# State-space loop: GpSimd multiplies 4 of 16 states by C instead of 5, VectorE 12 instead of 11

**Profile.** One profiled execution on the slowest core, in us unless ns is written; L12 is line 12 of the kernel. 1 busy time (PEld: TensorE's weight loads), 2 busy tenths in 40 slices (PEclk: granted clock), 3 DMA queues, 4 the chain that ended last, 5 costly groups with the idle time before them and its releaser, 6 DMA issues. The chain is left out here.

```text
span 4340.9 us, 47932 instructions
## 1 busy us (share of the span) xinstructions
PE 3687.4 (85%) x16250; PEld 2426.6 (56%) x16250; DVE 2674.0 (62%) x4154; ACT 1905.0 (44%) x2906; POOL 2173.2 (50%) x1142
## 2 busy tenths in 40 slices
PE   6999999975499996788888888888888867189999
PEld 3555555564466663455555555555555557176666
DVE  5444444447711113798899899998899996851111
ACT  3323333311121222777777777777777752022211
POOL 0000000000233331899999999999999980033332
PEclk8999999975599998888999899998899975569999
DMA  1000000033034443000000000000000005114443
GB/s 62 30 29 29 29 29 24 20 93 119 10 88 110 121 116 110 10 6 15 15 15 15 15 15 15 15 15 15 15 15 10 10 10 162 39 24 121 121 122 66
DMA packets 195571, 206.55 MB, mean 48 GB/s; under 512 B 37824, under 2 KB 182080, under 8 KB 195408
## 3 DMA queue, kind: packets, MB, share of 16 engines
q1 hardware_dynamic: 170832, 169.87, 12.7%
q0 software_dynamic: 24576, 34.62, 4.4%
HBM read 153.01 MB, written 51.45 MB: 47 GB/s over the span
## 5 line engine op out<-in xcount | busy, mean ns | idle before, releaser
L1415 POOL TENSOR_TENSOR b_hc<-b_du,b_b_all 128x1024 f32<-128x1024 f32 x512 | 1198.7, 2369 | 117.1 <-PE b_ps_y L1728 103.3
L1560 ACT ACTIVATE b_ps_a<-b_delta,b_a_log 128x512 f32<-128x512 f32 x1024 | 688.0, 690 | 255.5 <-DVE b_hc L1834 250.9
L1728 PEld LDWEIGHTS b_ps_y<-b_ident,b_hc 128*128 128x128 f32 x4096 | 546.6, 157 | 198.1 <-issue 88.1
L1834 DVE TENSOR_TENSOR_SCAN b_hc<-b_ps_a,b_carry,b_hc 128x512 f32<-128x512 f32 x512 | 624.5, 1266 | 44.5 <-ACT b_ps_a L1560 25.2
L1728 PE MATMUL b_ps_y<-b_ident,b_hc 128*128 128x128 f32 x4096 | 616.5, 301 | 32.8 <-POOL b_hc L1425 32.8
L1834 DVE TENSOR_TENSOR_SCAN b_hc<-b_ps_a,b_hc 128x512 f32<-128x512 f32 x512 | 607.8, 1215 | 50.6 <-ACT b_ps_a L1560 29.6
L1849 DVE TENSOR_TENSOR b_hc<-b_hc,b_ps_c 128x1024 f32<-128x1024 f32 x352 | 422.4, 1200 | 53.3 <-PE b_ps_c L1735 52.4
L228 POOL TENSOR_TENSOR a_sq<-a_hs 128x1024 f32<-128x1024 f32 x16 | 30.9, 1932 | 795.1 <-DVE a_hs L496 795.1
L1425 POOL TENSOR_TENSOR b_hc<-b_hc,b_c_some 128x1024 f32<-128x1024 f32 x160 | 379.0, 2369 | 7.2 <-DVE b_carry L1840 3.7
L360 PE MATMUL a_ring<-a_h,a_w_mlp 128*128 128x512 f32 x768 | 349.6, 617 | 0.0
L281 ACT ACTIVATE a_g<-a_ring,a_table 128x512 f32<-128x512 f32 x96 | 66.0, 687 | 467.6 <-PE a_ring L360 467.6
(11 more groups left out here) (386 smaller groups left out, 6004.7 us busy)
## 6 DMA issues: line engine op xcount, KB each, us to landing
f_w<-in_f_w SPq DMA_DIRECT2D x32, 1024.0 KB, 7.8
g_w<-in_f_w SPq DMA_DIRECT2D x32, 1024.0 KB, 7.7
b_xr<-x SPq DMA_DIRECT2D x17, 512.0 KB, 4.4
a_xt<-in_x SPq DMA_DIRECT2D x16, 512.0 KB, 4.0
a_xr<-in_x SPq DMA_DIRECT2D x16, 512.0 KB, 4.7
x<-a_yt SPq DMA_DIRECT2D x16, 512.0 KB, 3.2
f_xt<-x SPq DMA_DIRECT2D x16, 512.0 KB, 4.4
rows_tab<-f_xn SPq DMA_DIRECT2D x16, 512.0 KB, 3.2
```

What stands on the lines that cost most here:

```text
L1415: eng.tensor_tensor(hc[:, u % RING], du[:, Hu % 2, 2 * i:2 * i + 2], b_all[:, n].unsqueeze(1).broadcast_to([P, 2, CH]), ALU.mult).then_inc ...
L1560: eng.activation(ps_a[:, q % BANKS], delta[:, H % 2, 2 * i + j], ACT.Exp, scale=a_log[:, 2 * i + j, n:n + 1]).then_inc(a_ready, 1)
L1728: mm = eng.matmul(ps_y[:, t, j * P:j * P + P], hc[:, m % RING, j, t * P:t * P + P], ident[:, :], start=False, stop=m % NS == NS - 1, is_tr ...
L1834: eng.tensor_tensor_scan(h, ps_a[:, (2 * m + j) % BANKS], h, first, ALU.mult, ALU.add).then_inc(scanned, 1)
```

**Starting point.**

- median of 3 runs: 4341.23 us (4339.98 to 4346.04)
- profiled execution: 4342.63 us, span 4340.9 us, mean granted TensorE clock 0.874
- products delta·u·B (L1415) in 2000 to 3500 us: 423 (13.2 chunks of 32): 113.5 us per chunk
- busy in 3000 to 3500 us: GpSimd (POOL) 472.07, VectorE (DVE) 453.43, TensorE (PE) 431.95, ScalarE (ACT) 367.59 us of 500
- C product, mean of one, 2000 to 3500 us: GpSimd 2368 ns x132, VectorE 1200 ns x291
- GpSimd's wait for TensorE's sum, the ring being full, 2000 to 3500 us: 87.6 us in 55 waits

**Reference program.**

```python
x_conv = silu(_causal_dw_conv(x_in, conv_w, conv_b))
dt, Bm, Cm = jnp.split(x_conv @ W_x, [DT_RANK, DT_RANK + N_STATE], axis=-1)
delta = jax.nn.softplus(dt @ W_dt + b_dt)
dA  = jnp.exp(delta[..., None] * A)
dBu = delta[..., None] * Bm[:, :, None, :] * u[..., None]
def step(h, inp):
    dA_i, dBu_i, C_i = inp
    h = dA_i * h + dBu_i
    y = jnp.einsum('bdn,bn->bd', h, C_i)      # the "C products", summed over the states
    return (h, y)
```

**Patch.** The list of states whose C product GpSimd does goes from five to four, which are also placed otherwise; `c_some` has four rows instead of five, and the filling of the fifth row, in step 12 of each chunk, goes.

```diff
-    BY_POOL = (2, 5, 8, 11, 14)
+    BY_POOL = (2, 6, 10, 14)
     NP = len(BY_POOL)
...
-             12: (("c", 4, 1), ("project", 3, 0)), 13: (("convolve", 2, 1),), 15: (("convolve", 3, 0),),
+             12: (("project", 3, 0),), 13: (("convolve", 2, 1),), 15: (("convolve", 3, 0),),
```

**After the run.** The kernel now needs 0.72% more time.

| | before | after |
|---|---|---|
| median | 4341.18 us (4339.98 to 4346.04, 4 runs) | 4372.76 us (4371.49 to 4373.18, 4 runs) |
| ratio | | 1.0072, 95% interval 1.0057 to 1.0087 |
| profiled execution, span | 4342.63, 4340.9 us | 4373.18, 4371.4 us |
| mean granted TensorE clock | 0.874 | 0.868 |

The kernel is slower by 31.6 us, outside the predicted range of 4322 to 4370 us.

What follows compares the result with a forecast made beforehand. The loop was taken as bound by VectorE and GpSimd in turn. Two added products of 1.12 us less 1.8 us of recovered waits gave +0.4 us per chunk, about +7 us over 16 chunks: 4348 us, range 4322 to 4370 us.

Steps and rivals of the forecast that it cites:

- VectorE's product there: Steps 2 to 18 of a chunk: VectorE has no idle time, so one added C product costs +1.12 us in full.
- waits for GpSimd that go: Around the chunk's turn: of 2.26 us per chunk that GpSimd holds VectorE back, some 1.8 us are recovered.
- TensorE's added C row per chunk: TensorE's one more C row per chunk, net of the fill that goes: claimed small, no size given.
- a chunk changes by +0.4 us: Whole chunk: two added VectorE products of 1.12 us less 1.8 us of waits; about +7 us over 16 chunks.

**Why the prediction was wrong.**

A chunk of 32 steps is told here in two halves, cut where VectorE gates the output: the first from step 3 to 19, the second from step 19 to step 3 of the next chunk. Once per chunk, at step 19, TensorE idles for 2.8 to 3.1 us until VectorE's gating is done, and in some chunks its granted clock then falls to half, the level of 1.2 GHz; this is the fall spoken of below. The kernel was predicted at 4348 us, and 4372.76 us were measured.

- *Both engines run without a gap in steps 2 to 18, so VectorE's product there costs its full 1.12 us.* Right in kind, and a little high. The first half went from 52.45 to 53.36 us on average: by 1.12 us in every second chunk and by 0.66 us in the others. Moving one product there alone, and nothing else, lengthened it by 1.04 us, with state 11 and with state 5 alike. Over 15 chunks of the change it is 13.7 us.
- *In the second half the added product is paid for by waits for GpSimd that go, 1.8 us per chunk.* Right in kind where it stands alone, too high in the changed kernel. With only state 11's product of the second half moved, the second half took 60.0 to 60.1 us in all 15 chunks, as eight of 15 in the kernel before (59.9 to 60.2 us), and VectorE's waits for GpSimd fell from 29.8 to 12.7 us in the same 1500 us, about 13 chunks. In the changed kernel they fell only to 21.7 us, 0.6 us per chunk.
- *TensorE's added C row per chunk is small beside this.* Holds once the falls are gone. VectorE's waits for C rows rose from 43.8 to 72.1 us in 1500 us, but with TensorE's gap filled in both kernels they were 49.5 and 55.1 us, so most of the rise comes with the falls.
- *So a chunk changes by +0.4 us, the second half by 1.12 - 1.8 = -0.7 us of it.* This step failed: the second half was priced as if its length hung on VectorE, ScalarE and GpSimd alone, with TensorE's clock left out. It also depends on that clock, and its kinds stood side by side in the trace before: 59.9 to 61.2 us in ten of 15 chunks, 63.2 us in the five where the granted clock falls behind the gap of TensorE at step 19. After the change 13 of 15 chunks fall, and the mean second half grew from 61.27 to 62.47 us, by 1.20 us: 17.9 us over 15 chunks where the prediction had a saving. The mean clock of 0.874 on the page hides this, as do waits summed over all chunks.

The main cause of the slowdown is therefore the product added to VectorE in the first half: it costs 13.7 us there directly, and with it TensorE's clock falls in nearly every chunk, which costs about as much in the second half. That the fall is a cause and not a companion is shown by filling the gap with ten spare matmuls per chunk: no chunk falls at the gap then, and the changed kernel goes from 4372.76 to 4351.76 us with its first half unchanged. With the gap filled in both kernels the change costs 17.6 us, so some 14 of the 31.6 us go with the falls. That the first half is the place is shown by the split: in the kernel before, state 11's product moved in the first half alone gives 4378.45 us and falls in all 15 chunks, moved in the second half alone 4323.72 us and none. The two parts, +37 and -17 us, do not add up to the 31.6 us. The change also puts states 6 and 10 in place of 5 and 8, and what that placing does by itself was not tried.

The Trainium skill, on the page TensorE: Matmul & The Clock Gate (Part 1), says that "the default state is throttled, and activity releases the throttle". The trace agrees in kind: in the changed kernel the mean clock in the 8 us behind the unfilled gap was 0.79, between the levels of 1.2 and 2.4 GHz, in most chunks; behind the filled one it was 1.00 in all. Two of its 15 chunks, and ten before, kept 1.00 behind an unfilled gap.

What stays open is why the gap brings the fall in some chunks and not in others. Its length does not decide: before, it was 2.8 us in two of the five falling chunks and 3.1 us in the other three, and 2.8 to 3.1 us in the ten without. Where in the first half the product stands does not decide either, since moving state 5 and moving state 11 gave the same falls. The three kernels with the product added to the first half and the gap unfilled share two more things: the gap is 3.1 us in every chunk, where before it is 2.8 us in every second one; and 6 to 2 us ahead of the gating TensorE is busy for 88 to 94% of the time, where before, and with the second half's product moved alone, it is busy throughout. Whether these decide, or the length of the chunk, by where the gap lies in time, was not tried.

**What to carry to other kernels.**

Where two engines run gapless at one pace, shifting work between them pays only in the stretches where the receiver has waits; here the same product cost 1.0 us in one half of the loop and nothing in the other, so a shift is best decided by stretch, not for the whole loop. Compare the iterations of a loop with each other before pricing a change: two lengths of the same work, told apart by the granted clock, mean that a change may shift their mix and win or lose more than its own terms. An idle gap of TensorE ahead of a stretch where TensorE is busy nearly throughout is worth a trial of filling, even with useless matmuls: here it gained 21.0 us where 13 of 15 chunks fell and 6.9 us where five did.

**What the hardware showed that was not expected.**

- In one chunk of the changed kernel, the eight transposes behind the gap took 1.97 us where the clock had fallen, against 1.09 us in the same kernel with the gap filled, and the eight behind them 1.54 against 1.04 us. A second half with such a fall took 61.4 us where the later fall stayed short (mean clock 0.73 in the stretch 15 to 40 us behind the gating) and mostly 62.7 to 63.0 us where it was longer (0.66), against 60.1 us with no fall at the gap and a short later one.
- Ten matmuls of no use, 2.33 us of TensorE's time in each chunk, made the kernel before quicker by 6.9 us and the changed one by 21.0 us.
- Moving one product per chunk in the first half, 16 in all at 1.1 us each, cost 37 us with state 11 and 33 us with state 5; moving state 11's product in the second half gained 17 us.
